# Preparing both expert stages inside the attention ahead of them

## What was changed

The group table becomes a class whose steps are called from the attention blocks, and its own two blocks are gone. In layer 0 VectorE notes the first free rows (`first_free`) in the batch before the last and computes the table (`compute`) in the last; SyncE zeroes all 16 tails and then asks for the rows of the first four groups (`XEARLY`), and ScalarE asks for the first eight weights behind its last exponentials. In layer 1 VectorE computes the table in the last batch, SyncE writes the eight padded tails and asks for the first three weights (`WBUF1`) behind the last batch; the rows and the other five weights are asked for in the expert block as before. The buffers these loads fill are now allocated outside the stages. The wait for the attention's stores to `base` moves to where `base` is read. The instructions of the table are the same; the parts left out below only rename local tiles to members.

```diff
+XEARLY = 4
+WBUF1 = 3
...
+                gt.zero_spare(sp)
                 store_meta(0)
                 for b in range(NB):
                     if b + RX < NB:
                         load(b + RX)
+                    if b == NB - 1:
+                        gt.zero_tails(sp, range(E0))
                     if b >= 1:
                         store_base(b - 1)
                     if b + 1 < NB:
                         store_meta(b + 1)
+                sp.wait_ge(gt.zero_out, 16 * (E0 + 1))
+                for p in range(2):
+                    sp.wait_ge(scattered[p], SCAT * (NB // 2))
+                sp.wait_ge(gt.ready, 1)
+                for q in range(XEARLY):
+                    row = sp.value_load(k.table[0:1, q:q + 1, 0], min_val=0, max_val=E0 * REG)
+                    sp.dma_start(k.f0_x[:, q], xs_d[bass.ds(row, GRP), :].rearrange("(t p) d -> p t d", p=P)).then_inc(k.f0_x_in[q], 16)
                 store_base(NB - 1)
                 for p in range(2):
                     sp.wait_ge(meta_out[p], 16 * (NB // 2))
-                    sp.wait_ge(base_out[p], 16 * (NB // 2))
...
                     if b >= 1:
                         normalise(b - 1)
+                    if b + 1 == NB:
+                        gt.compute(dve)
                     if b + 3 < NB:
...
                         slots(b + 1)
+                    if b + 2 == NB:
+                        gt.first_free()
...
+                act.wait_ge(gt.ready, 1)
+                for q in range(NBUF):
+                    row = act.value_load(k.table[0:1, q:q + 1, 1], min_val=0, max_val=(E0 - 1) * P)
+                    act.dma_start(k.f0_w[q][:], we0_d[bass.ds(row, P), :]).then_inc(k.f0_w_in[q], 16)
...
+class GroupTable:
...
+    def zero_tails(self, eng, experts):
+        k = self.k
+        eng.wait_ge(self.fill_ready, 1)
+        for e in experts:
+            row = eng.value_load(self.fill[0:1, e:e + 1], min_val=0, max_val=self.n_exp * REG - GRP)
+            tail = k.pads[:, e].rearrange("p t d -> p (t d)") if self.paired else k.zeros[:]
+            eng.dma_start(self.xs_d[bass.ds(row, GRP), :].rearrange("(p t) d -> p (t d)", p=P), tail).then_inc(self.zero_out, 16)
+
+    def zero_spare(self, eng):
+        row = self.n_exp * REG
+        eng.dma_start(self.xs_d[row:row + GRP, :].rearrange("(p t) d -> p (t d)", p=P), self.k.zeros[:]).then_inc(self.zero_out, 16)
+
+    def first_free(self):
+        self.nc.vector.tensor_copy(self.fill[:], self.run[:]).then_inc(self.fill_ready, 1)
+
+    def compute(self, dve):
+        nc, k, run, n_exp, n_grp, paired = self.nc, self.k, self.run, self.n_exp, self.n_grp, self.paired
...
+            nc.vector.tensor_scalar(k.table[:, 0:n_grp, 0], self.moved[:, 2], float(spare), None, ALU.add).then_inc(self.ready, 1)
...
-        x = sb(name + "_x", [P, NBUF, GT, ROW if gated else D])
-        w = sb(name + "_w", [P, NBUF, wcols])
+        x = sb(name + "_x", [P, NBUF, GT, ROW]) if gated else k.f0_x
+        w = k.f1_w + [sb(f"{name}_w{q}", [P, wcols]) for q in range(WBUF1, NBUF)] if gated else k.f0_w
...
-                for q in range(NBUF):
+                for q in range(0 if gated else XEARLY, NBUF):
                     load(q, 0, q)
...
                     sp.wait_ge(meta_out, 16)
+                    for p in range(2):
+                        sp.wait_ge(k.base_out[p], 16 * (NB // 2))
...
-                for q in range(NBUF):
-                    load_weights(q, q)
+                if gated:
+                    for q in range(WBUF1, NBUF):
+                        load_weights(q, q)
...
                 bodies(sp, body)
+                sp.wait_ge(k.spares_out, 16)
+                gt.zero_tails(sp, range(E1))
+                sp.wait_ge(gt.ready, 1)
+                for q in range(WBUF1):
+                    col = sp.value_load(k.table[0:1, q:q + 1, 1], min_val=0, max_val=(E1 - 1) * P)
+                    sp.dma_start(k.f1_w[q][:], we1_d[bass.ds(col, P), :]).then_inc(k.f1_w_in[q], 16)
+                sp.wait_ge(gt.zero_out, 16 * E1)
...
                         if s in (5, 10, 14):
                             normalise(i, o, s // 5 - 1 if s < 14 else 2)
+                        if s == 9 and not nxt:
+                            gt.compute(dve)
...
                         if s == 15 and nxt:
                             slots(i, o + 1)
+                        if s == 15 and nxt and not nxt2:
+                            gt.first_free()
...
-        setup(nc, k, i)
-        layer0_attention(nc, k, i["x"], base, meta, xs)
-        group_table(nc, k, k.run0, E0, NG0, xs, "gt0")
-        expert_ffn(nc, k, 0, xs, ys, i["we0"], "f0", meta_d=meta, base_d=base, rows2_d=rows2)
-        layer1_attention(nc, k, ys, base, meta, i["rf"], rows2, qparts, kparts)
-        group_table(nc, k, k.run1, E1, NG1, rows2, "gt1", paired=True)
+        with ExitStack() as two:
+            sb, _, sem = allocators(nc, two)
+            k.bs = sb("bs", [P, 2, NT, D])
+            k.f0_x = sb("f0_x", [P, NBUF, GRP // P, D])
+            k.f0_w = [sb(f"f0_w{q}", [P, i["we0"].shape[1]]) for q in range(NBUF)]
+            k.f0_x_in, k.f0_w_in = ([sem(f"f0_{n}_in{q}") for q in range(NBUF)] for n in "xw")
+            with ExitStack() as one:
+                k.x0 = one.enter_context(nc.sbuf_tensor("x0", [P, RX0, NT, D], F32))
+                setup(nc, k, i)
+                layer0_attention(nc, k, i["x"], base, meta, xs, i["we0"])
+            expert_ffn(nc, k, 0, xs, ys, i["we0"], "f0", meta_d=meta, base_d=base, rows2_d=rows2)
+        k.f1_w = [ctx.enter_context(nc.sbuf_tensor(f"f1_w{q}", [P, i["we1"].shape[1]], F32)) for q in range(WBUF1)]
+        layer1_attention(nc, k, ys, base, meta, i["rf"], rows2, qparts, kparts, i["we1"])
         expert_ffn(nc, k, 1, rows2, out, i["we1"], "f1")
```

More of the change, by code:

```diff
@@ L194, in flags, with layer0_attention @@
     return (not (static and o == 0), *(not (static and o >= NB - n) for n in (1, 2, 3)))
-def layer0_attention(nc, k, x_d, base_d, meta_d, xs_d):
+def layer0_attention(nc, k, x_d, base_d, meta_d, xs_d, we0_d):
     RX, RN = RX0, 3
@@ L226, in layer0_attention @@
         attnT = sb("a_attnT", [P, L])
-        bs = sb("a_bs", [P, 2, NT, D])
         lg = sb("a_lg", [P, NT, E0])
@@ L236, in layer0_attention @@
         slotf = sb("a_slotf", [P, 2, NT])
+        gt = GroupTable(nc, k, sb, sem, k.run0, E0, NG0, xs_d, "gt0")
         dl = sb("a_dl", [P, NT])
@@ L259, in layer0_attention @@
         norm_done, wo_ps, wo_used = sem("a_norm"), sem("a_wo_ps"), sem("a_wo_used")
-        base_out = [sem(f"a_base_out{p}") for p in range(2)]
+        base_out, bs = k.base_out, k.bs
         dve_ln, dve_qkv, dve_main, pool_ln, pool_fac = (sem(f"a_{n}") for n in ("dve_ln", "dve_qkv", "dve_main", "pool_ln", "pool_fac"))
@@ L717, in __init__ @@
         self.spares_out, self.pads_made = sem("spares_out"), sem("pads_made")
-        self.x0 = sb("x0", [P, RX0, NT, D])
+        self.f1_w_in = [sem(f"f1_w_in{q}") for q in range(WBUF1)]
+        self.base_out = [sem(f"base_out{p}") for p in range(2)]
         self.x0_in = [sem(f"x0_in{p}") for p in range(RX0)]
@@ L745, in __init__ @@
         self.table = sb("table", [P, max(NG0, NG1), 2], mybir.dt.int32)
[L748 to L836, removed]
@@ new lines, with __init__ @@
+class GroupTable:
+    def __init__(self, nc, k, sb, sem, run, n_exp, n_grp, xs_d, name, paired=False):
+        self.nc, self.k, self.run, self.n_exp, self.n_grp, self.xs_d, self.paired = nc, k, run, n_exp, n_grp, xs_d, paired
+        steps = T // GRP
+        self.chain, self.fill_ready, self.zero_out, self.ready = (sem(name + n) for n in ("_chain", "_fill", "_zero", "_ready"))
+        self.fill = sb(name + "_fill", [P, n_exp], U32)
+        self.cnt = sb(name + "_cnt", [P, n_exp])
+        self.lim = sb(name + "_lim", [P, steps])
+        self.more = sb(name + "_more", [P, n_exp, steps])
+        self.ng = sb(name + "_ng", [P, n_exp])
+        self.upto = sb(name + "_upto", [P, n_exp])
+        self.before = sb(name + "_before", [P, n_exp])
+        self.row0 = sb(name + "_row0", [P, 2, n_exp])
+        self.begun = sb(name + "_begun", [P, n_grp, n_exp])
+        self.move = sb(name + "_move", [P, n_grp, n_exp])
+        self.moved = sb(name + "_moved", [P, 3, n_grp])
+        self.experts = sb(name + "_experts", [P, n_grp])
+        self.live = sb(name + "_live", [P, n_grp])
+        self.ahead = sb(name + "_ahead", [P, 2, n_grp])
+    def zero_tails(self, eng, experts):
[12 more added lines that the diff above has]
+        nc, k, run, n_exp, n_grp, paired = self.nc, self.k, self.run, self.n_exp, self.n_grp, self.paired
+        steps, spare = T // GRP, self.n_exp * REG
+        c = Chain(dve, self.chain, 0)
+        c.at(0)
+        nc.vector.tensor_scalar(self.row0[:, 0], k.iota[:, 0:n_exp], float(REG), None, ALU.mult)
+        c.link(nc.vector.tensor_scalar(self.lim[:], k.iota[:, 0:steps], float(GRP), None, ALU.mult))
```

(47 more changed lines are left out.)

## What the kernel has to compute

```python
xn = layernorm(x)
x = x + L0_attention(xn) + L0_ffn(xn)   # causal, 4 heads of 32; experts: gelu(x@W1 + b1)@W2 + b2, top 2 of 16
xn = layernorm(x)
x = x + L1_attention(xn) + L1_ffn(xn)   # 16 heads of 8, rotary factors; experts: (silu(x@g) * (x@u))@d, top 1 of 8
```

## The kernel as it stood

| | before |
|---|---|
| time, median of 3 | 1691.02 us |
| the profiled execution's own time, and its span | 1692.21 us, 1690.5 us |
| busy: TensorE, VectorE, ScalarE, GpSimd | 89%, 69%, 56%, 50% |
| experts 0, 381 to 535 us: TensorE busy, clock, DMA share, GB/s | 154.00 us of 154.00, 1.00, 1.01, 297 |
| experts 1, 1514 to 1680 us: the same | 163.09 us of 166.00, 1.00, 0.66, 205 |
| instructions of table 0 on VectorE | 354.48 to 364.29 us |
| instructions of table 1 on VectorE | 1485.27 to 1491.20 us |
| layer 0, last batch: GpSimd's last scatter issued; ScalarE's last exponentials end | 341.15 us; 343.24 us |
| layer 1, last batch: VectorE's last maxima end; ScalarE's last exponentials end | 1444.14 us; 1462.56 us |

### Profiler output for the unedited kernel

The page is one execution under the profiler, slowest core; times in us unless marked ns, Lnnn a source line. Parts: engine busy times, 40 slices in busy tenths (PEclk is TensorE's granted clock), DMA queues, the critical chain, the costliest instruction groups (busy, mean ns, idle before and its releaser), DMA issues. The chain is left out here.

```text
span 1690.5 us, 29816 instructions
## 1 busy us (share of the span) xinstructions
PE 1500.7 (89%) x9488; PEld 778.3 (46%) x9488; DVE 1174.4 (69%) x3105; ACT 941.4 (56%) x1805; POOL 844.9 (50%) x989
## 2 busy tenths in 40 slices
PE   3999998939996299999999999999999999639996
PEld 1444444429996133333333333333333333129996
DVE  3677777633333478989888898889988999224443
ACT  2555555514442137777777777777777777512221
POOL 4788888806001654556554655556555520104443
PEclk9999999959998559999999999999999999959998
DMA  1111111159998211122212221122211210067771
GB/s 34 50 53 51 58 57 46 52 160 277 300 299 241 68 52 47 55 75 72 62 46 62 76 61 55 56 71 75 64 52 55 67 57 5 26 214 233 237 239 64
DMA packets 141519, 165.75 MB, mean 98 GB/s; under 512 B 28010, under 2 KB 114154, under 8 KB 140138
## 3 DMA queue, kind: packets, MB, share of 16 engines
q1 hardware_dynamic: 86628, 70.75, 14.5%
q10 hardware_dynamic: 40912, 62.62, 12.0%
q0 software_dynamic: 13824, 30.47, 5.9%
HBM read 111.93 MB, written 51.30 MB: 97 GB/s over the span
## 5 line engine op out<-in xcount | busy, mean ns | idle before, releaser
L1529 DVE TENSOR_REDUCE c_mx<-c_ps_mx 128x1 f32<-128x512 f32 x1024 | 648.3, 682 | 86.9 <-PE c_ps_mx L1757 83.5
L1435 ACT ACTIVATE c_pt<-c_ps_e 128x512 f32<-128x512 f32 x1024 | 555.5, 602 | 198.0 <-PE c_ps_e L1729 193.5
L1757 PE MATMUL c_ps_mx<-c_kex,c_qst 72*128 72x512 bf16 x1024 | 399.4, 392 | 17.7 <-DVE c_mx L1529 9.4
L1729 PE MATMUL c_ps_e<-c_qst,c_kex 74*128 74x512 bf16 x1024 | 389.8, 383 | 1.7 <-ACT c_pt L1435 1.6
L1742 PE MATMUL c_ps_v<-c_pt,c_vp 128*32 128x512 f32 x2048 | 274.5, 608 | 1.1 <-ACT c_pt L1435 0.7
L1272 POOL DMA_INDIRECT c_gy<-ys,mt x128 | 124.3, 971 | 276.2 <-DMA mt<-meta 128.0
L1757 PEld LDWEIGHTS c_ps_mx<-c_kex,c_qst 72*128 72x128 bf16 x1024 | 100.9, 99 | 332.0 <-DVE c_mx L1529 230.0
L985 PE MATMUL f_ps_h<-f_xT,f_w 128*128 128x256 f32 x800 | 196.5, 385 | 0.0
L545 ACT ACTIVATE a_pt<-a_ps_s,temp 128x1024 f32<-128x1024 f32 (+3 forms) x128 | 113.1, 885 | 92.8 <-PE a_ps_s L635 90.4
L985 PEld LDWEIGHTS f_ps_h<-f_xT,f_w 128*128 128x128 f32 x800 | 145.4, 194 | 15.4
L487 POOL DMA_INDIRECT xs<-a_xn,a_meta x128 | 133.4, 1042 | 35.1 <-issue 32.6
(11 more groups left out here) (225 smaller groups left out, 1898.8 us busy)
## 6 DMA issues: line engine op xcount, KB each, us to landing
f_w<-in_we ACTq DMA_DIRECT2D x80, 321.0 KB, 4.5
f_w<-in_we ACTq DMA_DIRECT2D x40, 576.0 KB, 4.4
c_qst<-qparts SPq DMA_DIRECT2D x45, 384.0 KB
f_x<-rows SPq DMA_DIRECT2D x40, 257.0 KB, 3.9
f_x<-xs SPq DMA_DIRECT2D x80, 128.0 KB, 4.6
ys<-f_y ACTq DMA_DIRECT2D x80, 128.0 KB, 4.3
qparts<-c_qp SPq DMA_DIRECT2D x16, 384.0 KB, 2.5
c_kex<-kparts SPq DMA_DIRECT2D x48, 96.0 KB
```

Of the source, the lines that this page charges most:

```text
L1435: nc.scalar.activation(pt[:, s % 4, hl, :], ps_e[:, ring_bank(p, n)], ACT.Exp, scale=QSCALE).then_inc(exp_done, 1)
L1529: nc.vector.tensor_reduce(mx[:, g % 2, n % 16:n % 16 + 1], ps_mx[:, ring_bank(p, n)], AX, ALU.max).then_inc(mx_done, 1)
L1729: nc.tensor.matmul(ps_e[:, ring_bank(p, n)], kex[:, p, hl, kt * P:(kt + 1) * P], qst[:, p, HL * g + hl, :], start=True, stop=True).then_in ...
L1757: nc.tensor.matmul(ps_mx[:, ring_bank(p, n)], qst[0:SROW, p, HL * g + hl, qt * P:(qt + 1) * P], kex[0:SROW, p, hl, :], start=True, stop=Tr ...
```

## On the chip

New time over old: 0.9845, so faster.

The kernel took 1663.44 us (median of four runs, 1660.03 to 1669.48) against 1690.51 us for the one before (four runs, 1688.66 to 1691.55): a ratio of 0.9845, 95% interval 0.9815 to 0.9875, or 27.1 us less. The profiled execution took 1660.03 us, with a span of 1658.0 us.

A forecast was written before the change was run, and what follows sets the result against it. It took a serial hand-over, not arithmetic, to bound the kernel between each attention and its expert stage: 1691.0 - 18.4 (first boundary) - 13.1 (second) + 1 (clearing block) = 1660.5. Predicted 1660 us, range 1652 to 1669.

The forecast's parts named there:

- First boundary, forecast 18.4 us: Attention 0 to layer 0's experts: first expert matmul at about 356.5 instead of 374.92, 18.4 us saved.
- the 1 us that was forecast: Attention 0's end: the table's 9.8 us on VectorE, while it waits for softmax sums, delay it by about 1 us.
- The step that failed: First boundary: SyncE issues 16 tails from about 330 to 347.5, then four row loads to about 353.5.
- Second boundary, forecast 13.1 us: Attention 1 to layer 1's experts: the 13.1 us from first table instruction to first row load all go.
- That little would come back from the three early weights: Second boundary: little of the 10.7 us from first row load to first expert matmul is expected back.
- The table in VectorE's last batch: Layer 1's attention: VectorE has room for the 5.9 us table, since its maxima run ahead of the exponentials.
- One more clearing block, forecast +1 us: One more semaphore-clearing block in the kernel costs about 1 us.
- The way to a slower kernel: Expert stages end by transfers alone, weight waits eat early starts, longer lists lengthen attention: about 1700 us; slower 0.02.
- the forecast's premise: Expert stages: TensorE and transfers are both full, so each stage's end should follow its first matmuls.

## Review

### Why the prediction was right, and which of its terms were not

**The main cause.** The kernel lost 27.1 us because the group table and the zeroed tails both left the serial hand-over between attention and experts, at both boundaries (with them, at the first, up to 1.8 us of waiting for the attention's last store); the loads that the change makes early gave nothing that the times can tell. With the early loads taken out again the kernel took 1664.07 us, against 1663.44 with them and 1690.5 before, and the distances from the end of an attention to the first expert matmul were 9.47 and 21.60 us against 9.49 and 21.69 (24.73 and 35.83 before). Four runs of either kernel spread over 5 to 9 us, so the times alone would hide a gain of a few microseconds; in the traces the early loads bring the first matmul of the third group of rows 0.6 us nearer to the last sum of attention 0 (14.02 us against 14.60, and 30.37 before) and no nearer to the last scatter of attention 1 (30.98 against 30.82, and 44.96 before). Prepared for one layer alone the change saved 12.1 us (layer 0) and 13.3 us (layer 1), each with an interval of some 4 us to either side: no sign that one boundary's gain depends on the other's.

**The two lists are worth more together than one by one.** Before, the table ran on VectorE while SyncE and ScalarE wrote the tails, and the longer of the two set the length. Moving only the tables into the attentions took 1688.97 us, ratio 0.9985 with an interval that reaches 1.0; moving only the tails 1679.69 us. Their savings of 1.6 and 10.9 us make 12.5, half of what the move of both saves (26.3 us with no load made early). The block of its own that was left for the other list isn't the reason: with only the tails moved, the stretch up to the first row load is 10.25 and 6.35 us longer at the two boundaries than with both moved, and the table takes 9.75 and 5.85 of them. At the first boundary, from the last sum of attention to the first row load: 17.15 us before, 15.27 with the table moved, 13.37 with the tails moved, 3.12 with both. Up to 1.8 us of what each move gained there is neither list: it is SyncE's wait for the landing of the attention's last store to `base` (1.8 us before), which moved to where `base` is read. At the second boundary, where the tails are twice as large and land late (SyncE waited 5.8 us for them there), the tails were the longer list: 24.96 us before, 24.04, 18.91, and 12.56 with both.

**First boundary, forecast 18.4 us: mis-sized.** The distance from the last sum to the first expert matmul shrank by 15.2 us (24.73 to 9.49), and the attention's tail grew by 0.7 us, since VectorE does its last batch's sums behind the table: from the last batch's `meta` store to the start of the last sum it was 20.94 us before and 21.66 after, near the 1 us that was forecast (20.29 to 21.39 in the three traces without the table there, 21.54 to 22.19 in the five with it). So the net gain was 14.5, not 18.4. The step that failed was that SyncE would ask for the first rows as soon as its 17.5 us of tails were issued. The tails took 17.86 us, as sized, but SyncE then waited 3.8 us for them to land, because the eight early weights were in the same transfer engines. With the 1.7 us added by which the trace of the kernel after ran ahead, the rows were asked for at 353.9 us instead of 347.5; the four loads then took 3.9 us where 6 were allowed, and the first expert matmul came at 360.6 instead of 356.5. The stretch in which SyncE waits, in the kernel after (length, busy time of TensorE, its weight loads, VectorE, ScalarE and GpSimd, clock, DMA share, GB/s):

```profile
349.00:350.00 1.00, 0.40 (x2) 0.10 (x1) 0.56 (x1) 0.00 (x0) 0.00 (x0) 0.50 0.98 324
350.00:351.00 1.00, 0.00 (x0) 0.00 (x0) 0.18 (x1) 0.00 (x0) 0.00 (x0) 0.50 1.08 371
351.00:352.20 1.20, 0.00 (x0) 0.00 (x0) 0.00 (x0) 0.00 (x0) 0.00 (x0) 0.50 1.08 396
```

TensorE stops, and the transfer engines are full. With the weights held back until the tails had landed, the wait was 0.8 us; with layer 0 prepared early and its weights not held back it was 4.3 us in a second trace; and without any early load SyncE's waits show none for the tails. The Trainium skill, in "DMA: Bandwidth & Descriptors", section "Queues, rings and completion order", says that SyncE and ScalarE each own one ring on each of the same 16 engines, and that an engine goes round-robin between them; the 3.8 and 0.8 us agree. Yet the kernel with the weights held back was not faster (1664.43 us): ScalarE's eight issues, 8.05 us, then ended the block instead. An attention block of this kernel ends when the last engine has worked off its list, and here each list that was made longer at its end paid back what it loaded early: TensorE's first expert work stood 8.22 us behind the last sum with the early loads and 6.56 without, and found the rows of its first two groups landed in the one and waited for the second group in the other. This is why early loading was worth next to nothing at the first boundary.

**Second boundary, forecast 13.1 us: right, for the reason given.** From the last scatter to the first row load it was 24.96 us before and 12.60 after, 12.4 less. That little would come back from the three early weights was right as well: from that load to the first matmul it was 9.09 us with three weights early and 9.04 with none, and the matmul waited for the second group of rows in both. The 10.87 us of before is no measure of a gain: the eight traces show 8.56 to 10.81 us with three weights early and 8.75 to 10.87 without, in no order.

**The table in VectorE's last batch: right.** In layer 1 it ran from 1426.80 to 1432.66 us, while ScalarE still had exponentials to do until 1444. Soon behind it VectorE stood idle for 8.4 us, waiting for TensorE (9.3 at the same place before), so the table was paid from idle time.

**One more clearing block, forecast +1 us: not resolved.** The forecast named no row for this term, and the runs don't settle it. From the first expert matmul of layer 0's third group to attention 1's first cleared tile it was 159.86 us before, 160.93 after and between 159.81 and 160.97 in the seven kernels with the change or parts of it, each of which has that block. The 1.07 us of difference lie behind the expert stage's last sum.

**The way to a slower kernel did not come.** Between 381 and 500 us TensorE was busy for 119.00 of 119.00 us and the DMA share was 1.01, and the earlier starts were not given back: from the third group's first matmul to VectorE's last sum of the stage it is 154.71 us both before and after, as these lines show (before, then after).

```profile
380.77 1.03 PE L985 MATMUL f_ps_h<-f_xT,f_w 128*128 128x256 f32 x4
...
535.48 0.42 DVE L1072 TENSOR_TENSOR f_y<-f_ps_y,f_w 128x256 f32<-128x256 f32 x1 [0.47 <-PE f_ps_y L995]
```

```profile
363.46 1.03 PE L1000 MATMUL f_ps_h<-f_xT,f_w 128*128 128x256 f32 x4
...
518.17 0.42 DVE L1088 TENSOR_TENSOR f_y<-f_ps_y,f_w 128x256 f32<-128x256 f32 x1 [0.47 <-PE f_ps_y L1010]
```

Layer 1's stage takes 158.74 us in both by the same count, and all eight traces agree with these two lengths within 0.01 us. So the forecast's premise, that the end of a stage follows its first matmuls, holds, though not wholly for its reason: in layer 1's stage the DMA share was 0.66, and only TensorE was full.

**The total.** 14.5 us net at the first boundary and 14.1 at the second, both up to the first expert matmul, make 28.6, against 27.1 measured (21 to 31 by its interval) and 31.5 forecast for the two, 30.5 with the clearing block. That the total fits better than the first boundary owes a little to chance: 3.9 us too much there, 1.0 too little at the second. (Up to layer 0's third group the first boundary's net gain is 15.6 us; the 1.07 us behind that stage take the rest.) The two profiled spans differ by more (32.5 us): attention 1 was 2.2 us shorter in that run and the stretch up to the last `meta` store of attention 0 1.7 us. Neither belongs to the change: attention 1 took 925.8 to 931.0 us in eight traces, without order by what had been moved, and that store came between 327.8 and 331.2 us.

### What to carry to other kernels

Before moving one list out of a serial hand-over, see which lists run side by side in it: the longest sets its length, and half a move can be worth next to nothing (1.6 us for the table here) where the whole is worth 26 us. Loads made early at the end of a block help only if their issue doesn't become the last thing the block does, and if the work ahead of them has landed; so take out the early loads once and see whether they carry anything. An idle engine's room for a table is read from its own rows, and here it cost 0.7 us in one layer and nothing that shows in the other.

### What the runs showed of the hardware

The eight early weights, asked for from 343.60 us on, put off the landing of the zeroed tails: SyncE waited 3.8 us for them, against 0.8 with the weights held back, though all but the last few tails had been asked for by the time the weights began. And some 12.5 us between the last scatter of attention 1 and the first load of the experts are left in all kernels that prepare that stage early, with almost nothing running in them:

```profile
1455.90:1467.50 11.60, 0.00 (x0) 0.00 (x0) 0.00 (x0) 0.00 (x0) 0.01 (x1) 0.50 0.03 11
```

The granted clock stands at 0.50 in them, its lower level of 1.2 GHz, and layer 1's experts start at that level too: their first twelve matmuls (128x256) took 5.09 us, the next twelve 2.75. What these 12 us consist of, beside the end of the block and the clearing of its semaphores, was not tried.
